# A histogram by matmul with its two one-hots exchanged: 25 block columns as the weight, 128 place columns as the data

## The chip, the cores and the metric

The kernel runs on one core of one Trainium2 chip. The metric is the device time of one execution in microseconds (us), the median of several runs; less is better. The engines named below are PE (TensorE: matmuls; PEld are its weight loads), DVE (VectorE), ACT (ScalarE), POOL (GpSimd) and SP (SyncE, which issues most transfers).

## The reference

A graph attention layer and a mixture-of-experts layer over 3125 nodes of 256 features, with 50000 edges:

```python
qkv = x @ Wqkv + bqkv                       # x layer-normed, 3125 nodes
s, t = (edge_index[0], edge_index[1])       # 50000 edges
compat = einsum((q[s]*SCALE + ea@Wq_rpe), (k[t] + ea@Wk_rpe))
attn = segment_softmax(compat, s, n)
out = segment_sum(v[t] * attn, s, n)        # x = x + out
...                                          # then top-2 of 8 experts, 256 -> 512 -> 256, on every node
```

The kernel first sorts the edges by their source node `s`, so that each softmax segment lies together. This case is about the counting at the start of that sort.

## The kernel before

**Layout of the edges.** Edge e sits on partition e // 392: 128 partitions with 392 columns each. A source node number is split in a block (s >> 7, one of NB = 25) and a place in the block (s & 127). The block one-hots of all edges are built first, on DVE: `hiA[partition, block, column]` in bf16 (L636). In memory two neighbouring blocks of one column are 392 elements (784 bytes) apart.

**Pass 1, the histogram (L639 to L658, L1349 to L1358).** The 392 columns go in NBATCH = 49 batches of TB = 8. For each batch DVE writes the place one-hot `loB[k]`, [128 partitions, 128 places, 8 columns] in bf16 (L642), in two buffers in turn; two neighbouring places of one column are 16 bytes apart. PE then issues 8 matmuls that all accumulate in `bank[7]` (PSUM), one for each column: weight `loB[k][:, :, j]` (128 columns), data the 25 columns of `hiA` for that edge column. After 392 of them, `bank[7][place, block]` holds how many edges each node has. The helper `batches` writes batches 0, 1 and 48 out in line; the other 46 are run by a hardware loop of two batches a turn (23 turns), in which the column of `hiA` comes from the loop register. DVE builds batch i only after the semaphore `hist` says that batch i-2 has been used.

**From counts to places (L654 to L675).** DVE rounds the counts up to groups (`full_i`, `tot`), PE sums them over places with two fp32 matmuls (`ones` and `upper`, L1362, L1363), and DVE makes each node's first slot (`cnt[0]`).

**Pass 2 (from L709 on DVE, L1388 on PE, L1178 on ACT, L531 on POOL).** For each of the 49 batches again: `onehot`, 8 matmuls `tile_counts` (L1394), 8 transposes of `loB` (L1398), ACT's copy `loBT` (L1196), 16 matmuls `spread_sources` (L1406), 8 fp32 matmuls `look_up` (L1416), then the positions `pos` on DVE (L752). With `pos` and the record `recb` POOL sends 8 scatters for each batch (L539) to `sorted_edges`. Before its first scatter POOL also waits for `pad_done`: 48 transfers (L395, L396) by SP's queue that fill `sorted_edges` with padding, issued during the histogram. The attention part starts when all 392 scatters have landed (`after_sort`).

The order on each engine is the order in the code; no scheduler changes it.

Of the kernel before, what the change touches and what calls it, by code (L numbers as in the profile page):

```python
# [5 lines left out]
P = 128  # L6
ALU = mybir.AluOpType
# [31 lines left out]
def gnn_ffn(nc, x, src, dst, edge_attr, Wqkv, bqkv, Wk_rpe, bk_rpe, Wq_rpe, bq_rpe,  # L39
# [12 lines left out]
    KV = KW + DIM  # L52
    KD = DIM // P
    NX, _, HID = W1.shape
    MH = HID // P


    NB = -(-N // P)
# [5 lines left out]
    TB = 8  # L64
    NBATCH = -(-E // (EP * TB))
# [7 lines left out]
    G = 4  # L73
# [51 lines left out]
    with ExitStack() as ctx:  # L125
        where = [ctx]

        def sb(name, shape, dt=F32):
            return where[0].enter_context(nc.sbuf_tensor(name, shape, dt))

        def sem(name):
            return ctx.enter_context(nc.semaphore(name))

        bank = [ctx.enter_context(nc.psum_tensor(f"bank{n}", [P, 512], F32)) for n in range(8)]


        ident = sb("ident", [P, P])
# [26 lines left out]
        hiA = sb("hiA", [EP, NB, EC], BF16)  # L164
        loB = [sb(f"loB{n}", [EP, P, TB], BF16) for n in range(2)]
        lo_no = sb("lo_no", [EP, P, TB], BF16)
        loBT = [sb(f"loBT{n}", [P, TB, P]) for n in range(2)]
        cnt = [sb(f"cnt{n}", [P, TB, NB]) for n in range(2)]
        picked = sb("picked", [EP, TB, NB])
# [13 lines left out]
        full_i = sb("full_i", [P, NB], I32)  # L183
# [117 lines left out]
        yg = [acc[:, n * CC * DIM:(n + 1) * CC * DIM].rearrange("p (q d) -> p q d", q=CB) for n in range(2)]  # L301
        ffn.close()

        names = """past_end in_src in_x in_ea in_w in_small consts identb_ready a_ready lo_ready onehot hist full tot_sb base_mm chain
            base_ready blk_ready pad_ready pad_done lnchain normed xT_done xT_copied qkv_done table_ready
            kv_stored moments loB_ready loB_used sbc_done loBT_ready cnt_ready lk_done within_ready
            pos_chain pos_ready recb_ready scat0 scat1 rec_ready0 rec_ready1 rec_ready2 rec_ready3
# [8 lines left out]
        S = {n: sem(n) for n in names}  # L316
# [6 lines left out]
        def batches(engine, body):  # L323

            body(0, 0)
            body(1, 1)
            with engine.Fori(2, NBATCH - 1, 2) as i:
                body(i, 0)
                body(i + 1, 1)
            body(NBATCH - 1, 0)  # L330
# [274 lines left out]
        def _(dve):  # L605
            V = nc.vector
# [44 lines left out]


            dve.wait_ge(S["hist"], NBATCH)
            V.tensor_scalar(full_i[:, :], bank[7][:, 0:NB], float(G - 1), None, ALU.add).then_inc(S["full"], 1)  # L654
            dve.wait_ge(S["full"], 1)
            V.tensor_scalar(full_i[:, :], full_i[:, :], GROW, GROW, ALU.logical_shift_right, ALU.logical_shift_left).then_inc(S["full"], 1)
            dve.wait_ge(S["full"], 2)
# [684 lines left out]
        def _(pe):  # L1342
            T = nc.tensor
# [5 lines left out]
            def histogram(i, k):  # L1349
                pe.wait_ge(S["onehot"], i + 1)  # L1350
                for j in range(TB):
                    mm = T.matmul(bank[7][:, 0:NB], loB[k][:, :, j],  # L1352
                                  hiA[:, :, bass.ds(i * TB + j, 1)].rearrange("p n a -> p (n a)"),
                                  start=(isinstance(i, int) and i == 0 and j == 0),
                                  stop=(isinstance(i, int) and i == NBATCH - 1 and j == TB - 1), skip_group_check=True)
                mm.then_inc(S["hist"], 1)

            batches(pe, histogram)  # L1358
            pe.wait_ge(S["consts"], 9)
            pe.wait_ge(S["tot_sb"], 1)  # L1360

            T.matmul(bank[7][:, 64:64 + NB], ones[:, :], tot[:, :], start=True, stop=True, skip_group_check=True)  # L1362
# [290 lines left out]
```

## Time and profile before

| | |
|---|---|
| median of 3 runs | 1963.36 us (1961.98 to 1964.62) |
| the profiled execution | 1961.78 us, with a span of 1960.0 us |
| histogram, first to last matmul (L1352) | 19.8 to 81.5 us |
| counts to places, first tiles of pass 2 | 81.5 to 96.2 us |
| scatters of the sort (L539) | 96.2 to 620 us |
| attention groups | 620 to about 1500 us |
| routing, experts, output | about 1500 to 1960 us |

The span runs from the first to the last instruction in the profile; 1.8 us of the profiled execution's time lie outside it. Busy times of PE are modelled from the records, so they say when PE was at work and not how well.

### The profile page before, as it was taken

Reading aid. Unit: us, or ns where it says so; the run is one execution under the profiler, and the core shown is the slowest. Engines: PE = TensorE matmul, PEld = TensorE weight load, DVE = VectorE, ACT = ScalarE, POOL = GpSimd, SP = SyncE. Lnnn points to the kernel's source line nnn. Section 1 sums busy time; section 2 is a strip of 40 time slices with the busy share of each in tenths; the row PEclk is TensorE's granted clock in tenths of the full one; section 3 lists DMA queues with packets and bytes.
Section 4 is the critical chain, followed back from the end, with each engine's and each line's share of the span. In section 5 each row is a group of like instructions: output and inputs, shape, how many; then the busy total and the mean of one; then the engine's idle time right before and its main releaser. Section 6 shows DMA issues by size and latency. Waiting matters only on the chain.

```text
span 1960.0 us, 41151 instructions
## 1 busy us (share of the span) xinstructions
PE 1470.5 (75%) x9029; PEld 1120.1 (57%) x9030; DVE 1301.4 (66%) x4361; ACT 666.0 (34%) x2265; POOL 1102.9 (56%) x1111
## 2 busy tenths in 40 slices
PE   5877877777873788888888888888875343999991
PEld 4756656656662666666666666666654242656560
DVE  6566666656665788888888888888776773444444
ACT  4333232322322444444444444444332111222220
POOL 1077777777777666666666666676552554121210
PEclk9976666666665999999999999999998556999996
DMA  9911111111112666666666666666995322111116
GB/s 263 349 34 33 37 32 33 38 32 33 38 32 73 175 175 172 172 172 173 173 172 170 171 175 173 166 179 166 150 149 89 137 77 98 57 57 56 58 49 207
DMA packets 142323, 235.10 MB, mean 120 GB/s; under 512 B 53045, under 2 KB 99770, under 8 KB 141914
## 3 DMA queue, kind: packets, MB, share of 16 engines
q0 software_dynamic: 53776, 155.75, 30.8%
q1 hardware_dynamic: 88522, 79.06, 13.9%
q8 instruction: 10, 0.16, 0.0%
q14 instruction: 15, 0.12, 0.0%
HBM read 180.79 MB, written 53.92 MB: 120 GB/s over the span
## 4 chain that ended last, share of the span: by engine, by line
PE 32%; issue 20%; DVE 19%; POOL 12%; DMA 8%; ACT 5%; DVEq 3%; ACTq 0%; POOLq 0%; SPq 0%
POOL sorted_edges L539 11%; PE bank L1594 6%; PE bank L1610 5%; PE bank L1480 5%; PE bank L1477 5%; DVE cc L835 4%; PE bank L1474 4%; DMA kv<-kv_table,rec 3%; ACT ke L1251 3%; DMA sorted_edges<-recb,pos 3%; PE bank L1352 3%; DVEq L882 2%; DVE prod L829 2%; DVE same L739 2%; PE bank L1487 2%
## 5 line engine op out<-in xcount | busy, mean ns | idle before, releaser
L557 POOL DMA_INDIRECT kv<-kv_table,rec x564 | 564.6, 1001 | 301.1 <-issue 249.1
L539 POOL DMA_INDIRECT sorted_edges<-recb,pos x392 | 400.9, 1023 | 211.7 <-issue 116.0
L1510 PE MATMUL bank<-wv,ohw 128*128 128x272 f32 x1128 | 298.9, 408 | 1.5 <-DVE wv L876 1.5
L1510 PEld LDWEIGHTS bank<-wv,ohw 128*128 128x128 f32 x1128 | 204.2, 191 | 39.1 <-DVE wv L876 1.6
L1251 ACT ACTIVATE ke<-bank 128x256 f32<-128x256 f32 x282 | 92.9, 381 | 375.1 <-PE bank L1480 375.1
L1474 PE MATMUL bank<-Wrpe,eaT 116*128 116x256 bf16 x564 | 111.0, 279 | 116.7 <-issue 85.0
L600 POOL DMA_INDIRECT expert_results<-yt,dest x57 | 54.4, 955 | 224.2 <-DVE yt L1101 224.2
L876 DVE TENSOR_TENSOR wv<-kv,wv 128x1024 f32<-128x1024 f32 x141 | 172.9, 1226 | 0.0
L1477 PE MATMUL bank<-q_tab,ohT 128*128 x846 | 142.1, 276 | 0.0
L1480 PE MATMUL bank<-kv,identb 128*128 128x256 bf16 x846 | 141.4, 277 | 0.0
L1416 PEld LDWEIGHTS bank<-cnt,loBT 128*128 128x128 f32 x784 | 130.4, 260 | 9.2 <-issue 9.1
L829 DVE TENSOR_TENSOR prod<-bank,ke 128x256 f32<-128x256 f32 x282 | 106.4, 419 | 43.9 <-ACT ke L1251 43.8
L1416 PE MATMUL bank<-cnt,loBT 128*128 128x25 f32 x784 | 134.5, 328 | 0.3 <-DVE cnt L719 0.2
L1474 PEld LDWEIGHTS bank<-Wrpe,eaT 116*128 116x128 bf16 x564 | 44.5, 99 | 146.4 <-issue 141.9
L1594 PE MATMUL bank<-W1s,xtT 128*128 x228 | 115.4, 629 | 15.4 <-issue 8.2
L726 DVE TENSOR_TENSOR eres<-ea_raw,recb 128x144 f32<-128x144 bf16 (+1 forms) x49 | 15.1, 308 | 157.5 <-ACT recb L1187 157.5
L739 DVE SCALAR_TENSOR_TENSOR same<-bank,s_f,lower 128x128 bf16<-128x128 f32 x392 | 110.0, 345 | 0.0
L1610 PE MATMUL bank<-W2s,hidT 128*128 x456 | 108.2, 380 | 0.9 <-DVE hidT L1094 0.9
L1394 PE MATMUL bank<-hiA,loB 128*128 (+1 forms) x392 | 54.4, 243 | 69.6 <-DVE loB L642 69.5
L870 DVE TENSOR_TENSOR diff<-cc,bank 128x64 f32<-128x64 f32 x141 | 31.1, 221 | 112.0 <-PE bank L1497 112.0
L1089 DVE TENSOR_TENSOR hsum<-bank,b1s 128x512 f32<-128x512 f32 x57 | 39.4, 692 | 95.4 <-PE bank L1594 95.4
L1325 ACT ACTIVATE hid<-hsum 128x512 f32<-128x512 f32 x57 | 35.9, 629 | 189.6 <-DVE hsum L1089 189.6
(243 smaller groups left out, 3174.3 us busy)
## 6 DMA issues: line engine op xcount, KB each, us to landing
sorted_edges<-padrec SPq DMA_DIRECT2D x47, 366.0 KB
rec<-sorted_edges SPq DMA_DIRECT2D x141, 122.0 KB
kv<-kv_table,rec POOLq DMA_INDIRECT x564
xt<-routed_rows SPq DMA_DIRECT2D x57, 129.0 KB, 2.1
acc<-expert_results SPq DMA_DIRECT2D x5, 1280.0 KB, 7.1
sorted_edges<-recb,pos POOLq DMA_INDIRECT x392, 2.2
W1s<-in_L_ffn_W SPq DMA_DIRECT2D x2, 2048.0 KB, 15.3
W2s<-in_L_ffn_W SPq DMA_DIRECT2D x4, 1024.0 KB, 9.5
```

The source lines that it names most:

```text
L539: nc.gpsimd.indirect_dma_start(rec_dram, bass.IndirectOffsetOnAxis(pos[k][:, j:j + 1], 0), recb[k][:, j, :], None).then_inc(S[f"scat{k}"], 16)
L557: nc.gpsimd.indirect_dma_start(kv[k][:, j, :], None, kv_dram, bass.IndirectOffsetOnAxis(rec[k][:, j, F_T:F_T + 1].bitcast(I32), 0)).then_i ...
L739: V.scalar_tensor_tensor(same[:, j, :], bank[4 + j // 4][0:EP, (j % 4) * P:(j % 4) * P + EP], col, lower[0:EP, 0:EP], ALU.is_equal, ALU.mu ...
L876: V.tensor_tensor(wv[k % 2][:, :, :, 0:DV], kv[k][:, :, KW:KV].rearrange("p j (h d) -> p j h d", d=DV), wv[k % 2][:, :, :, DV:DVA].to_broa ...
L1251: ins = A.activation(ke[:, 2 * a:2 * a + 2, :], bank[3 + a][:, :].rearrange("p (j c) -> p j c", c=2 * DH)[:, :, DH:2 * DH], ACT.Copy)
L1416: mm = T.matmul(bank[6][0:EP, j * NB:(j + 1) * NB], loBT[k][:, j, 0:EP], cnt[k][:, j, :], start=True, stop=True, skip_group_check=True)
L1474: T.matmul(o[:, j, :], eaT[k % 2][:, (2 * n + j) * P:(2 * n + j + 1) * P], Wrpe[:, :], start=(j == 0), stop=False, skip_group_check=True)
L1477: T.matmul(o[:, :, 0:DH], ohT[k % 2][:, :], q_tab[:, bass.ds(here, 1), a, :].to_broadcast([P, 2, DH]), start=False, stop=False, skip_group ...
L1480: mm = T.matmul(o[:, :, DH:2 * DH], identb[:, :], kv[k][:, pair, 0:KW].bitcast(BF16)[:, :, a * DH:(a + 1) * DH], start=False, stop=(a == P ...
L1510: mm = T.matmul(bank[7][:, 0:AW], oh32[k][:, :], wv[k % 2][:, j, :, :].rearrange("p h d -> p (h d)"), start=(j == 0), stop=(j == G - 1))
L1594: mm = T.matmul(bank[1 + k][:, :], xtT[k][:, a, :], W1s[:, a, bass.ds(ex * HID, HID)], start=(a == 0), stop=(a == KD - 1))
L1610: mm = T.matmul(bank[5 + k][:, 0:DIM], hidT[k][:, m * P:(m + 1) * P], W2s[:, m, bass.ds(ex * DIM, DIM)], start=(m == 0), stop=(m == MH - 1))
```

## The change

The two operands of the histogram's matmul change places. The block one-hot's 25 columns are now the weight, and the 128 columns of `loB[k]` the data; the result lies the other way round, `bank[7][block, place]`. After the last matmul DVE copies these 25 x 128 counts to a new tile `histT`, PE transposes them once with `ident` to columns 192 to 216 of the same bank, and DVE goes on from there. Pass 2 and all the rest are as before.

```diff
+        histT = sb("histT", [NB, P])
...
             dve.wait_ge(S["hist"], NBATCH)
-            V.tensor_scalar(full_i[:, :], bank[7][:, 0:NB], float(G - 1), None, ALU.add).then_inc(S["full"], 1)
+            V.tensor_copy(histT[:, :], bank[7][0:NB, 0:P]).then_inc(S["hist_copied"], 1)
+            dve.wait_ge(S["hist"], NBATCH + 1)
+            V.tensor_scalar(full_i[:, :], bank[7][:, 192:192 + NB], float(G - 1), None, ALU.add).then_inc(S["full"], 1)
...
             def histogram(i, k):
                 pe.wait_ge(S["onehot"], i + 1)
                 for j in range(TB):
-                    mm = T.matmul(bank[7][:, 0:NB], loB[k][:, :, j],
-                                  hiA[:, :, bass.ds(i * TB + j, 1)].rearrange("p n a -> p (n a)"),
-                                  start=(isinstance(i, int) and i == 0 and j == 0),
+                    mm = T.matmul(bank[7][0:NB, 0:P], hiA[:, :, bass.ds(i * TB + j, 1)].rearrange("p n a -> p (n a)"),
+                                  loB[k][:, :, j], start=(isinstance(i, int) and i == 0 and j == 0),
                                   stop=(isinstance(i, int) and i == NBATCH - 1 and j == TB - 1), skip_group_check=True)
                 mm.then_inc(S["hist"], 1)

             batches(pe, histogram)
             pe.wait_ge(S["consts"], 9)
+            pe.wait_ge(S["hist_copied"], 1)
+            T.transpose(bank[7][:, 192:192 + NB], histT[:, :], ident[0:NB, 0:NB]).then_inc(S["hist"], 1)
             pe.wait_ge(S["tot_sb"], 1)
```

On PE, the second batch inside the histogram's loop and the loop's end, before. A row reads line, operation, result <- data, weight; `ISA` is the register instruction that works out the address of the column of `hiA`.

```order
L1350 REGISTER_ALU
L1352 ISA [waits onehot]
L1352 MATMUL bank7<-hiA,loB1 128x25
L1352 ISA
L1352 MATMUL bank7<-hiA,loB1 128x25
...
L1352 MATMUL bank7<-hiA,loB1 128x25
L327 REGISTER_ALU
L327 COMPARE_AND_BRANCH
```

The same place in the changed kernel:

```order
L1353 REGISTER_ALU
L1356 ISA [waits onehot]
L1356 MATMUL bank7<-loB1,hiA 25x128
L1356 ISA
L1356 MATMUL bank7<-loB1,hiA 25x128
...
L1356 MATMUL bank7<-loB1,hiA 25x128
L328 REGISTER_ALU
L328 COMPARE_AND_BRANCH
```

There is still one register instruction ahead of each matmul, and the same two at the loop's end; only the operands and the shape have changed.

On PE again, the end of the histogram and the matmuls after it, before:

```order
L1352 MATMUL bank7<-hiA,loB0 128x25 [waits onehot]
L1352 MATMUL bank7<-hiA,loB0 128x25 x7
L1362 MATMUL bank7<-tot,ones 128x25 [waits tot_sb,consts]
L1363 MATMUL bank7<-tot,upper 128x25
L1373 MATMUL bank3<-ident,xl 128x128 [waits base_ready,normed,identb_ready,in_w]
```

And in the changed kernel:

```order
L1356 MATMUL bank7<-loB0,hiA 25x128 [waits onehot]
L1356 MATMUL bank7<-loB0,hiA 25x128 x7
L1364 MATMUL bank7<-ident,histT 128x25 [waits hist_copied,consts]
L1367 MATMUL bank7<-tot,ones 128x25 [waits tot_sb]
L1368 MATMUL bank7<-tot,upper 128x25
```

One transpose (L1364) has come in between, which waits for a DVE copy that DVE starts after the last histogram matmul.

## Rows read from the trace of the kernel before

**Rows 1.** Busy us and instructions of each engine in two stretches.
```profile
core 0: us, PE busy (x) PEld busy (x) DVE busy (x) ACT busy (x) POOL busy (x), PEclk, DMA share, GB/s
19.80:81.50 61.70, 53.44 (x392) 49.04 (x392) 32.91 (x49) 35.77 (x107) 0.00 (x0) 1.00 1.01 331
96.20:620.00 523.80, 393.38 (x2436) 309.50 (x2434) 333.69 (x1574) 157.37 (x531) 400.19 (x392) 0.62 0.12 34
```

**Rows 2.** Timeline around the first scatter: start, us, engine, line, operation, idle before.
```profile
95.13 0.17 DVE L752 TENSOR_TENSOR pos<-prior,within 128x8 int32<-128x8 f32 x1
96.22 1.14 POOL L539 DMA_INDIRECT sorted_edges<-recb,pos  x1 [88.08 <-DVE pos L752]
```

**Rows 3.** The scatters' line: durations in ns, then idle us before them and times.
```profile
L539 POOL DMA_INDIRECT sorted_edges<-recb,pos x392: 954/958/4336, 96.2 to 619.8; - x196
...
  issue: 116.0, 366
  DVE pos L752: 95.1, 24
```

**Rows 4.** Timeline of the histogram: its first two batches, two turns of the loop, its end.
```profile
19.79 1.12 PEld L1352 LDWEIGHTS bank<-hiA,loB 128*128 128x128 bf16 x16 [19.47 <-DVE hiA L636]
...
75.93 2.24 PE L1352 MATMUL bank<-hiA,loB 128*128 x16 [0.35 <-issue]
...
78.33 0.69 DVE L642 TENSOR_TENSOR loB<-lo_no,srcb 128x1024 bf16<-128x1024 bf16 x1 [0.41 <-PE bank L1352]
...
78.52 2.93 PE L1352 MATMUL bank<-hiA,loB 128*128 x24 [0.35 <-issue]
```

**Rows 5.** The histogram's line; PEldq is PE's sequencer.
```profile
L1352 PEld LDWEIGHTS bank<-hiA,loB x392: 140/144/175, 19.8 to 81.2; 128*128 128x128 bf16 x196
L1352 PE MATMUL bank<-hiA,loB x392: 217/244/250, 19.8 to 81.2; 128*128 x184, 128*128 128x25 bf16 x12
L1352 PEldq FUSED_REGOPS  x368: 46/46/46, 21.4 to 80.4; - x184
```

**Rows 6.** Timeline: the 16 matmuls of L1406, at three times in pass 2.
```profile
88.47 1.91 PE L1406 MATMUL bank<-identb,srcb 128*128 128x128 bf16 x16
...
98.55 1.06 PE L1406 MATMUL bank<-identb,srcb 128*128 128x128 bf16 x16
...
143.63 1.96 PEld L1406 LDWEIGHTS bank<-identb,srcb 128*128 x16 [0.82 <-issue]
```

**Rows 7.** Two lines of the attention part: weight load and matmul of each.
```profile
L1461 PEld LDWEIGHTS bank<-identb,new x141: 85/85/88, 625.8 to 1486.7; 128*16 128x16 bf16 x141
L1461 PE MATMUL bank<-identb,new x141: 222/223/276, 625.8 to 1486.7; 128*16 128x128 bf16 x141
...
L1496 PEld LDWEIGHTS bank<-ident,segm x141: 132/133/178, 641.5 to 1503.0; 16*128 16x128 f32 x141
L1496 PE MATMUL bank<-ident,segm x141: 202/230/285, 641.5 to 1503.1; 16*128 16x16 f32 x141
```

**Rows 8.** Timeline from counts to places, and two rows of pass 2.
```profile
81.49 0.18 DVE L654 TENSOR_SCALAR full_i<-bank 128x25 int32<-128x25 f32 x1 [1.09 <-PE bank L1352]
...
81.92 0.18 DVE L658 CAST tot<-full_i 128x25 f32<-128x25 int32 x1
...
82.25 0.59 PE L1362 MATMUL bank<-tot,ones 128*128 128x25 f32 x2 [0.80 <-DVE tot L658]
...
86.58 0.66 PE L1373 MATMUL bank<-ident,xl 128*128 128x128 f32 x2 [3.31 <-DVE xl L689]
...
98.82 0.42 DVE L697 TENSOR_TENSOR kvrow<-bank,bias 128x256 f32<-128x256 f32 x1 [1.62 <-PE bank L1380]
```

**Rows 9.** The transfers queued behind the padding, their size, and when DMA falls idle.
```profile
80.47 4.65 SPq L398 DMA_DIRECT2D W1s<-in_L_ffn_W  x2
...
W1s<-in_L_ffn_W SPq DMA_DIRECT2D x2, 2048.0 KB, 15.3
...
94.00:96.00 2.00, 2.00 (x18) 1.71 (x18) 1.65 (x8) 0.49 (x1) 0.00 (x0) 1.00 0.38 135
```

More of the change, by code:

```diff
@@ L302, in gnn_ffn @@
         ffn.close()
-        names = """past_end in_src in_x in_ea in_w in_small consts identb_ready a_ready lo_ready onehot hist full tot_sb base_mm chain
+        names = """past_end in_src in_x in_ea in_w in_small consts identb_ready a_ready lo_ready onehot hist hist_copied full tot_sb base_mm chain
             base_ready blk_ready pad_ready pad_done lnchain normed xT_done xT_copied qkv_done table_ready
```

## The prediction

> **What bounds the kernel now.** I read the busy time by stretch first, because the change touches only the first 4% of the span. During the histogram PE is busy 53.44 of 61.70 us and DVE 32.91; after it come 524 us of scatters, in which POOL is busy 400.19 us and PE's work varies [rows 1]. Next, the timeline where the two meet: `pos` of the first batch ends at 95.30 us and POOL's first scatter starts at 96.22, with DVE's `pos` as its releaser [rows 2]. Then the scatters' own line: 392 of them, 958 ns each; idle before them is 116.0 us of issue, 0.3 each, and 95.1 us of waiting for `pos`, of which 88.08 is that first wait, so 7.0 us over 23 others, again 0.3 each [rows 2, 3]. POOL therefore runs at its own pace from the first scatter to the last. So a shift of the first `pos` moves the first scatter and, us for us, the end of the kernel, and nothing that PE does faster or slower inside pass 2 counts. The question is how much later or sooner the first `pos` comes.
>
> **What bounds the histogram.** Its timeline is regular: one turn of the loop, two batches, is 16 matmuls in 2.24 us and then 0.35 us of issue, 2.59 us [rows 4]. DVE's `onehot` takes 0.69 us and waits 0.41 us for PE, so DVE is not the bound. For PE there are two candidates, the data path and the sequencer. The first two batches, written out in line, do the same 16 matmuls with weight loads that span 1.12 us: (1.12 - 0.14) / 15 = 65 ns apart. In the loop they are (2.24 - 0.24) / 15 = 133 ns apart. The shapes are equal; what the loop adds is one register instruction per matmul (368 of them, 8 for each of the 46 batches, 46 ns long) [rows 4, 5]. So the loop is bound by PE's sequencer at some 125 to 133 ns a matmul, and the width of weight and data does not set it. Does it matter that the register now addresses the weight and not the data? L1406 has just that, a weight at a loop register's address: at 143.63 its 16 weight loads span 1.96 us; the last takes some 0.1 of it (0.085 and 0.144 in [rows 5, 7]), so (1.96 - 0.1) / 15 = 124 ns [rows 6]. The same pace.
>
> **The change part by part.**
>
> *The 46 batches in the loop (368 matmuls).* The turn of 2.59 us stays as long as one matmul takes PE's array less than 2.59 / 16 = 162 ns. The weight load gets narrower, which gains nothing. The data grow from 25 to 128 columns. What do 128 bf16 columns cost here? The 16 matmuls of L1406 have that width, side by side in memory: at 98.55 us they span 1.06 us, of which the last is 0.22 [rows 6, 7], so 56 ns each, and at 88.47 us 1.91 us, of which the last is about 0.3 at this slower pace, so 107 ns each. That is 128 columns at 2.4 and at 1.2 GHz, though the column of granted clock shows 1.00 for the histogram [rows 1]. The histogram lies before the rise. 107 is under 162.
>
> But `loB`'s columns are not side by side; they are 16 bytes apart, and the trace has no 128-column data of that kind, so I bound it. Below: 56 ns. Above: `hiA` is read 25 columns, 784 bytes apart, within a matmul of 65 ns, so at most 2.6 ns a column and 333 ns for 128. Between them, the ends of pairs: the matmul ends after its weight load's end by 223 - 85 = 138 ns for 128 plain columns and by 230 - 133 = 97 for 16 fp32 ones [rows 7], by 244 - 144 = 100 (plus some 7 ns between the two starts) for the 25 of `hiA` [rows 5]. If plain bf16 columns cost 0.42 ns and fp32 twice that, both cases of rows 7 leave a base of 84 to 85, and `hiA`'s 25 columns cost 107 - 85 = 22 ns: 0.88 ns each, 112 for 128. These ends are modelled, so this is a weak row, but it is the nearest. I take 107 to 112 ns: hidden in the loop, cost 0.
>
> *The three batches in line (24 matmuls).* Here there is no register instruction, and the pace goes from 65 to 107 ns: 8 x 42 = 0.34 us each. Batch 0 holds back the `onehot` of batch 2 and the loop's start; batch 48 ends the histogram. Batch 1 lies beside DVE's work on batch 2. On the path: 2 x 0.34 = +0.7 us.
>
> *The transposition at the end.* DVE's copy of 128 fp32 columns out of PSUM: between 0.18 (25 columns) and 0.42 (256), by proportion 0.18 + 0.24 x 103/231 = 0.29. From DVE's end to PE: 82.25 - 82.10 = 0.15. One fp32 transpose: half of the pair's 0.66, up to 0.44 when alone; above, 0.59, a whole fp32 matmul of two passes. Back to DVE: 81.49 - 81.45 = 0.04 [rows 4, 8]. Sum 0.29 + 0.15 + 0.44 + 0.04 = +0.92 us (0.7 to 1.1). Queued behind on PE are the two fp32 matmuls and all of pass 2, which waited for these counts anyway; `tot`, `cnt`, POOL's first scatter come late by the same 0.9.
>
> *The clock.* With 128 columns in 125 ns instead of 25, PE's array has more to do, and the clock may be at 2.4 GHz when the histogram ends and not only at 98 us. On the path after the histogram the fp32 matmuls (0.59 + 0.60, by half), the new transpose and the first 8 of `loB` (from 107 to some 60 ns each) would shorten by about 0.8 us together. I count half of it, -0.4.
>
> *Sum:* 0 + 0.7 + 0.92 - 0.4 = +1.2 us, ends -0.1 and +2.0. On the profiled execution's 1961.78 us that is 1963.0; on the median, 1.6 us higher and what is measured against, 1963.36 + 1.2 = 1964.6 us. The measurement tells about 0.2% (3.9 us) from no change, so this is "same".
>
> **A rule against the change.** The row: no row shows what 128 columns 16 bytes apart cost; my middle value says twice the plain price at 2.4 GHz. By the Trainium skill (Advanced Engine Details and Errata, section Memory Cachelines) SBUF reads that stay within one 16-byte line keep full rate, it takes two hits on a line to hide the memory's latency, and an access that goes to another line each time pays a penalty. In `loB` each column is a line of its own, and the change makes PE read 128 of them as data per matmul instead of 25. With a penalty up to three times the plain 0.42 ns the sum stays as it is; above that the slower rival below decides.
>
> **The rivals.**
>
> *Faster: the weight load, not the sequencer, sets the loop.* For it: the weight load of 144 ns is longer than the spacing, and PEld is busy 49.04 us of 61.70 [rows 1, 5]. Against it: the same loads go 65 ns apart in line. If so, the 25-column load frees the loop down to the data's 107 ns: 16 x (133 - 107) = 0.42 us a turn, x 23 = 9.6 us, less 1.6: 1955 us. It would be real only while something else does not hold the first scatter: the padding. `W1s`, 2 x 2 MB, is queued behind it from 80.47 us, and DMA falls idle near 94.8 us [rows 9]; 4.2 MB at 331 GB/s [rows 1] is 12.7 us, so the padding is through by about 82 us at the earliest. A gain up to 9 us is possible, one of 14 is not. Chance 0.08.
>
> *Slower: data 16 bytes apart cost more than 162 ns.* For it: the rule above, and that a weight load of `loB` takes 144 ns, where the bf16 one of 16 plain columns takes 85 [rows 5, 7]. Against it: the 0.88 ns of `hiA`. The point from which it decides is 162 / 128 = 1.27 ns a column. At 2.6 ns a turn is 16 x 0.333 = 5.33 us, +2.74 x 23 = 63 us; two batches in line add 16 x 0.268 = 4.3, the end 0.9: 2032 us. Halfway, at 1.9 ns (243 ns), it is 1.30 x 23 + 16 x 0.178 + 0.9 = 34 us: 1997 us. So anything between 1966 and 2032. Chance 0.17.
>
> *The shift does not arrive.* 0.9 us pass between `pos` and the first scatter where later ones start at POOL's pace; if POOL is held by something else there, +1.2 becomes 0: 1963.4 us. It is the same verdict, chance 0.1 inside the 0.75 of the forecast's side.
>
> **How the numbers follow.** No measurable change 0.75; faster 0.08; slower 0.17. The forecast's own range is 1962 to 1967. With the faster rival's middle taken in and the slower one's near end, 1957 to 1970 leaves out most of the 0.17 and a part of the 0.08: 8 in 10.
>
> **What will show it.** In the profile after: a loop turn of 2.59 us with one register instruction per matmul (right) or above it, with the data's spacing as the bound (second rival), or below it (first rival); the batches in line at 107 ns; a copy of 0.3 and a transpose of 0.4 us ahead of `full_i`; the first scatter near 97.4 us; 523.6 us from there to the last scatter, as now. I am wrong if the loop's turn changes, or if scatters stop being issued at POOL's own pace.

## The result: slower by 28 us, where no change was forecast

| | median | runs | lowest to highest |
|---|---|---|---|
| before | 1962.68 us | 4 | 1961.98 to 1964.62 |
| after | 1990.89 us | 4 | 1988.24 to 1992.46 |

The ratio after to before is 1.0141, interval 1.0123 to 1.0158: slower by 28.2 us. The forecast was 1964.6 us, in a range of 1957 to 1970. What came is the slower rival: data columns 16 bytes apart cost more than 162 ns a matmul. Its decision point was 1.27 ns a column; the chip takes 1.77.

Busy time by stretch in the profile of the changed kernel; the columns are those of [rows 1].

```profile
core 0: us, PE busy (x) PEld busy (x) DVE busy (x) ACT busy (x) POOL busy (x), PEclk, DMA share, GB/s
19.80:109.10 89.30, 89.28 (x392) 48.33 (x392) 33.02 (x48) 35.69 (x107) 0.00 (x0) 1.00 0.84 282
109.10:124.60 15.50, 10.84 (x73) 9.63 (x73) 10.37 (x52) 3.68 (x12) 0.00 (x0) 1.00 0.01 2
124.60:648.00 523.40, 392.95 (x2436) 310.22 (x2434) 334.07 (x1574) 157.39 (x531) 399.80 (x392) 0.63 0.11 34
```

The histogram takes 89.30 us instead of 61.70, and PE is busy in all of it but 0.02 us, where 8 us were free before [rows 1]. The stretch of the scatters is as long as it was, with the same work in it. The histogram's line, as in [rows 5]:

```profile
L1356 PEld LDWEIGHTS bank<-loB,hiA x392: 123/123/138, 19.8 to 108.5; 128*25 x184, 128*25 128x25 bf16 x12
L1356 PE MATMUL bank<-loB,hiA x392: 387/405/409, 19.8 to 108.8; 128*25 128x128 bf16 x196
L1356 PEldq FUSED_REGOPS  x368: 46/46/46, 22.7 to 105.5; - x184
who waited for it (us, times):
  DVE loB L643: 53.4, 47
  DVE histT L655: 2.9, 1
```

The first and the last of 392 matmuls start at 19.8 and 108.8 us: 89.0 / 391 = 228 ns apart. The register instructions are still there, 46 ns each. The weight load got 21 ns shorter, but the matmul's own row went from 244 to 405 ns. DVE waited for PE 47 times, 1.14 us on average. The timeline in three places, in the form of [rows 4, 8]: the loop, from the histogram's end to the places, and the first scatter.

```profile
54.62 11.78 PE L1356 MATMUL bank<-loB,hiA 128*25 128x128 bf16 x51
54.73 0.69 DVE L643 TENSOR_TENSOR loB<-lo_no,srcb 128x1024 bf16<-128x1024 bf16 x1 [1.12 <-PE bank L1356]
...
56.55 0.69 DVE L643 TENSOR_TENSOR loB<-lo_no,srcb 128x1024 bf16<-128x1024 bf16 x1 [1.14 <-PE bank L1356]
...
109.20 0.28 DVE L655 COPY histT<-bank 25x128 f32<-25x128 f32 x1 [2.95 <-PE bank L1356]
...
109.62 0.27 PE L1364 MATMUL bank<-ident,histT 25*128 25x25 f32 x1 [0.46 <-DVE histT L655]
...
109.93 0.18 DVE L657 TENSOR_SCALAR full_i<-bank 128x25 int32<-128x25 f32 x1 [0.45 <-PE bank L1364]
...
116.86 1.91 PE L1411 MATMUL bank<-identb,srcb 128*128 128x128 bf16 x16
...
124.61 1.14 POOL L540 DMA_INDIRECT sorted_edges<-recb,pos  x1 [116.47 <-DVE pos L755]
```

DVE's one-hots start 1.82 us apart, so a loop turn is 3.64 us (16 x 228 ns) and PE runs 51 matmuls through without a gap; the 0.35 us of issue between turns [rows 4] is hidden now. DVE's waits for PE, 0.41 us in [rows 4] and 0.80 before the turn's other one-hot, became 1.12 and 1.14. The balance:

| place | before | after | difference |
|---|---|---|---|
| DVE starts after the last histogram matmul | 81.49 | 109.20 | +27.71 |
| `full_i` starts (copy and transpose between) | 81.49 | 109.93 | +28.44 |
| first scatter starts | 96.22 | 124.61 | +28.39 |
| first to last scatter | 523.6 | 523.2 | -0.4 |
| span | 1960.0 | 1989.1 | +29.1 |

Of the 28.4 us, 27.7 are made in the histogram and 0.7 by the transposition, and they arrive at the end about one to one. The scatters' line, as in [rows 3]:

```profile
L540 POOL DMA_INDIRECT sorted_edges<-recb,pos x392: 954/958/4036, 124.6 to 647.8; - x196
...
  issue: 116.3, 367
```

### The profile page after: what moved, and what is told of

Its sections match the earlier page's. It is cut to its first block, busy times and chain, and to the rows that moved or that the text cites. A ratio compares the mean times of both kernels' runs of the same rounds, so it can differ in the third digit from the quotient of the medians.

```text
span 1989.1 us, 41154 instructions
## 1 busy us (share of the span) xinstructions
PE 1510.5 (76%) x9030; PEld 1122.1 (56%) x9031; DVE 1303.5 (66%) x4362; ACT 666.2 (33%) x2265; POOL 1105.3 (56%) x1111
## 4 chain that ended last, share of the span: by engine, by line
PE 34%; issue 19%; DVE 18%; POOL 12%; DMA 8%; ACT 5%; DVEq 3%; ACTq 0%; POOLq 0%; SPq 0%
POOL sorted_edges L540 11%; PE bank L1599 6%; PE bank L1615 5%; PE bank L1485 5%; PE bank L1482 5%; PE bank L1356 4%; DVE cc L838 4%; PE bank L1479 4%; DMA kv<-kv_table,rec 4%; ACT ke L1254 3%; DMA sorted_edges<-recb,pos 3%; DVEq L885 2%; DVE prod L832 2%; DVE same L742 2%; PE bank L1492 2%
## 5 line engine op out<-in xcount | busy, mean ns | idle before, releaser
L1399 PE MATMUL bank<-hiA,loB 128*128 (+1 forms) x392 | 54.1, 243 | 68.9 <-DVE loB L643 68.7
L1356 PE MATMUL bank<-loB,hiA 128*25 128x128 bf16 x392 | 89.3, 406 | 19.8 <-DVE loB L643 19.8
L643 DVE TENSOR_TENSOR loB<-lo_no,srcb 128x1024 bf16<-128x1024 bf16 x98 | 67.5, 689 | 53.4 <-PE bank L1356 53.4
```

Of the source, the lines that this page charges most:

```text
L1356: mm = T.matmul(bank[7][0:NB, 0:P], hiA[:, :, bass.ds(i * TB + j, 1)].rearrange("p n a -> p (n a)"), loB[k][:, :, j], start=(isinstance(i, ...
```

## The experiments

What had to be told apart: that the step between data columns sets 228 ns (A); that a narrow weight load no longer goes beside the matmul before it (B); that 128 columns run in lowered clock (C); that the register's address costs more on the weight (R). The data tell A from all others if `loB` is laid out otherwise and nothing else changes.

| run | median us (runs) | before on that chip (runs) | ratio (interval) |
|---|---|---|---|
| e1_swap_plain | 1991.46 (4) | 1962.17 (9) | 1.0152 (1.0136 to 1.0167) |
| e2_before_inline | 1952.73 (5) | 1962.17 (9) | 0.9952 (0.9938 to 0.9965) |
| e3_swap_inline | 1990.04 (4) | 1962.17 (9) | 1.0142 (1.0126 to 1.0157) |
| e4_probe | 2099.28 (1) | | |
| e5_swap_step8 | 1963.39 (11) | 1962.72 (21) | 1.0000 (0.9990 to 1.0010) |
| e6_swap_step4 | 1963.68 (11) | 1962.72 (21) | 1.0004 (0.9994 to 1.0013) |
| e7b_swap_plain_pass1 | 1968.26 (6) | 1961.94 (9) | 1.0031 (1.0018 to 1.0043) |
| e8_swap_step8_inline | 1953.94 (4) | 1962.72 (21) | 0.9955 (0.9940 to 0.9971) |

e4 ran once, and only distances inside its trace are used.

**The swap with `loB` side by side (e1).** The changed kernel with another layout of `loB`:

```diff
-        loB = [sb(f"loB{n}", [EP, P, TB], BF16) for n in range(2)]
-        lo_no = sb("lo_no", [EP, P, TB], BF16)
+        loB = [sb(f"loB{n}", [EP, TB, P], BF16) for n in range(2)]
+        lo_no = sb("lo_no", [EP, TB, P], BF16)
...
-                                       cols.unsqueeze(1).to_broadcast([EP, P, TB]), ALU.is_equal)
+                                       cols.unsqueeze(2).to_broadcast([EP, TB, P]), ALU.is_equal)
...
-                                  loB[k][:, :, j], start=...
+                                  loB[k][:, j, :], start=...
```

> The changed kernel with `loB` and `lo_no` laid out [partition, column of the batch, place], so that the 128 places of one column lie side by side. Theory A (the data's stride: each data column in a 16-byte line of its own costs PE 1.78 ns): the matmuls go back to the sequencer's 124 ns in the loop and 107 or less in line; a loop turn of 2.6 to 2.9 us (DVE's one-hot may get slower in this layout and then sets it), total 1962 to 1972 us. Theory B (the weight load of 25 columns 784 bytes apart takes 121 ns and does not overlap the matmul before it, 107 + 121 = 228): `hiA` is as before, so the spacing stays 228 ns and the total near 1991 us.

Its total is no better than that of the change, and yet the histogram is fast again. Its matmuls, two turns' rows of the timeline and the scatters:

```profile
L1356 PE MATMUL bank<-loB,hiA x392: 278/304/314, 20.4 to 86.0; 128*25 128x128 bf16 x196
...
59.64 2.36 DVE L643 TENSOR_TENSOR loB<-lo_no,srcb 128x1024 bf16<-128x1024 bf16 x2 [0.36 <-PE bank L1356]
...
61.01 2.32 PE L1356 MATMUL bank<-loB,hiA 128*25 128x128 bf16 x16 [0.41 <-DVE loB L643]
...
L540 POOL DMA_INDIRECT sorted_edges<-recb,pos x392: 954/959/4337, 102.5 to 649.9; - x196
```

The last histogram matmul starts at 86.0 us and not at 108.8: with the data's step gone, 22.8 us of the delay go, although weight and data are still exchanged. That is for A. But the new layout took something from DVE: one `onehot` takes some 1.2 us and not 0.69 (two in 2.36), so DVE sets the turn, 2.36 + 0.36 = 2.72 us. And `onehot` is used again in pass 2: from the first scatter to the last it is now 649.9 - 102.5 = 547.4 us instead of 523.6. The 23.8 us lost there are 0.49 for each of the 49 batches, close to the 0.53 by which one `onehot` is longer. Whether that is its cause, e7b asks below.

**Batches in line (e2 on before, e3 on after).** All 49 histogram batches on PE are written out, without the loop and its register instructions:

```diff
-            batches(pe, histogram)
+            for i in range(NBATCH):
+                histogram(i, i % 2)
```

> The kernel before, with all 49 histogram batches of PE written out in line instead of 46 of them in a hardware loop, so no register instruction stands between matmuls (DVE keeps its loop). Theory S (PE's sequencer set the loop's pace before): spacing 63 ns, DVE's one-hot and the handover set the pace, 1.6 to 2.2 us for two batches, the histogram ends near 60 to 72 us; the padding's transfers then hold the first scatter at some 88 to 91 us, total 5 to 8 us less than before, about 1956 us. Theory W (the weight load of 144 ns set it): no change, 1963 us.

> The changed kernel with all 49 histogram batches of PE in line, without register instructions. If PE's data path sets the pace at 228 ns (theories A and B alike), nothing moves: spacing 228 ns, total near 1991 us. If it were the register that now addresses the weight which costs (theory R), the spacing falls to about 107 ns and the total to 1956 to 1964 us.

In before it gives 9.4 us. Its timeline at the histogram's end, at the first `pos` and at the first scatter; then that line's row and one of its waits:

```profile
55.44 2.15 DVE L642 TENSOR_TENSOR loB<-lo_no,srcb 128x1024 bf16<-128x1024 bf16 x3 [0.17 <-PE bank L1352]
...
58.36 0.19 DVE L654 TENSOR_SCALAR full_i<-bank 128x25 int32<-128x25 f32 x1 [0.77 <-PE bank L1352]
...
77.75 0.17 DVE L752 TENSOR_TENSOR pos<-prior,within 128x8 int32<-128x8 f32 x1
...
87.90 1.14 POOL L539 DMA_INDIRECT sorted_edges<-recb,pos  x1 [79.75 <-DMA sorted_edges<-padrec]
...
L539 POOL DMA_INDIRECT sorted_edges<-recb,pos x392: 954/958/4124, 87.9 to 610.1; - x196
...
  DMA sorted_edges<-padrec: 79.8, 1
```

Three one-hots in 2.15 us are 0.72 each, with 0.69 of DVE's work in them: the histogram is now bound by DVE, and ends at 58.36 us instead of 81.49. So PE's sequencer did set its pace before. Of the 23.1 us only 8.3 reach the first scatter (96.22 to 87.90), because the padding's DMA releases it and no longer `pos`, which is there at 77.75. In the changed kernel the same edit does nothing:

```profile
L1356 PE MATMUL bank<-loB,hiA x392: 387/406/410, 19.8 to 108.8; 128*25 128x128 bf16 x196
...
  DVE loB L643: 53.5, 47
```

The same start, end and waits as with the loop. With a static address on the weight and no register instruction the pace is still 228 ns. R has fallen: what holds PE is its weight or its data path, and not its sequencer.

**Each operand by itself (e4).** Behind the histogram, groups of 16 matmuls are added whose results nothing reads, in 16 forms and then all of them once more; all the work of the kernel is still done besides, so the total says nothing. Two of the forms:

```diff
+            for n in range(16):
+                T.matmul(bank[6][0:25, 0:128], identb[:, 0:NB], loB[0][:, :, n % TB], start=True, stop=True, ...)
+            for n in range(16):
+                T.matmul(bank[6][0:25, 0:128], identb[:, 0:NB], hiA[:, :, :].rearrange("p n c -> p (n c)")[:, n:n + 509:4], ...)
```

> The changed kernel with groups of 16 extra matmuls right after the histogram, into unused PSUM, each group with another pair of weight and data (their results are not used), once as they come and once after a row of fp32 matmuls that should lift the clock. Only the spacing within each group counts. Theory A: 128 data columns 16 bytes apart cost 228 ns with a plain weight as with `hiA` as weight, and `hiA` as weight with plain data costs 107 ns at 1.2 GHz or 56 at 2.4; bf16 strides of 2, 4 and 8 bytes cost as plain or rise in proportion, strides of 16, 32 and 64 bytes are alike. Theory B: `hiA` as weight costs 228 with plain data too, and a plain weight with 16-byte data costs 107. Theory C (the cost is 2 cycles of the lowered clock a column): the 228 ns falls to 107 once the clock is up; under A it stays 228 at either clock.

The timeline of the groups: start, us of all 16, line, data and weight by name (the data stand first).

```profile
108.99 3.83 PE L1366 MATMUL bank<-loB,hiA 128*25 128x128 bf16 x16
...
112.64 3.81 PE L1368 MATMUL bank<-loB,identb 128*25 128x128 bf16 x16
...
116.27 1.88 PE L1370 MATMUL bank<-identb,hiA 128*25 128x128 bf16 x16
...
118.08 1.16 PE L1372 MATMUL bank<-hiA,loB 128*128 128x25 bf16 x16
...
119.09 0.92 PE L1374 MATMUL bank<-hiA,identb 128*128 128x25 bf16 x16
...
123.04 1.11 PE L1380 MATMUL bank<-hiA,identb 128*25 128x128 bf16 x16
...
123.99 2.03 PE L1382 MATMUL bank<-hiA,identb 128*25 128x128 bf16 x16
...
125.83 3.81 PE L1384 MATMUL bank<-hiA,identb 128*25 128x128 bf16 x16
...
129.47 3.89 PE L1386 MATMUL bank<-hiA,identb 128*25 128x128 bf16 x16
...
133.18 3.65 PE L1388 MATMUL bank<-hiA,identb 128*25 128x128 bf16 x16
...
170.85 3.81 PE L1402 MATMUL bank<-loB,identb 128*25 128x128 bf16 x16
174.48 1.88 PE L1404 MATMUL bank<-identb,hiA 128*25 128x128 bf16 x16
...
183.96 3.81 PE L1418 MATMUL bank<-hiA,identb 128*25 128x128 bf16 x16
```

A group's us less the row's duration of one matmul, divided by 15, is the spacing; for L1366 that is (3.83 - 0.41) / 15 = 228 ns. Where the first step or two of a group are uneven, the table has the usual step between two starts.

| line | weight | data | ns apart |
|---|---|---|---|
| L1366 | `hiA`, 25, 784 B apart | `loB`, 128, 16 B apart (the change) | 228 |
| L1368 | 25 side by side | `loB`, 128, 16 B apart | 227 |
| L1370 | `hiA`, 25, 784 B apart | 128 side by side | 107 |
| L1372 | `loB`, 128, 16 B apart | `hiA`, 25, 784 B apart (before) | 60 |
| L1374 | 128 side by side | `hiA`, 25, 784 B apart | 47 |
| L1380 | 25 side by side | 128, 4 B apart | 58 |
| L1382 | 25 side by side | 128, 8 B apart | 116 |
| L1384 | 25 side by side | 128, 16 B apart | 227 |
| L1386 | 25 side by side | 128, 32 B apart | 232 |
| L1388 | 25 side by side | 128, 64 B apart | 217 |

With plain data the change's weight goes at 107 ns (L1370), with a plain weight its data still take 227 (L1368): B has fallen, A is shown with everything else equal. The later pass over the same groups, from 167 us on, gives the same spacings for the spaced data, although the granted clock goes back and forth between its two levels there (columns as in [rows 1]):

```profile
170.90:174.40 3.50, 3.50 (x17) 1.87 (x16) 0.00 (x0) 0.00 (x0) 0.00 (x0) 0.50 0.00 0
184.00:187.50 3.50, 3.50 (x18) 1.77 (x16) 0.00 (x0) 0.00 (x0) 0.00 (x0) 1.00 0.00 0
```

At a step of 16 bytes L1402 goes at 227 ns with 0.50 granted (1.2 GHz), L1418 at 227 with 1.00 (2.4 GHz). Plain data do follow the level (107 ns at 1.2 GHz, L1404; 56 at 2.4, as in [rows 6]). So a data path held by this step doesn't speed up with the clock: C has fallen. The trace's record of the clock has its first entry at 122.7 us; ahead of it the column reads 1.00 although plain data go at 107 ns (L1370). So the 1.00 in the rows of the histogram says nothing of its level either.

The prices from 8 bytes on fit one number. At 16 bytes a column costs 227 / 128 = 1.77 ns, at 8 bytes 0.91 (two in 16 bytes: 1.81), at 32 bytes 1.81, at 64 bytes 1.70. So PE seems to get a new 16 bytes of a partition about every 1.8 ns. The 58 ns at 4 bytes (2.4 GHz) fit that too, but plain data take nearly as long (56), so there it needn't be what holds. fp32 data bear it out: L1392, L1394 and L1396, with steps of 8, 16 and 32 bytes, take 114, 227 and 232 ns for a pass over 128 columns. And `hiA`, 25 columns far apart, takes 47 ns once the weight is quick to load (L1374), so at most 1.88 ns a column; 25 x 1.8 = 45 fits, though no group shows that the data and not the weight set the 47. With `loB` as the weight that is hidden under the load's 60 ns (L1372).

**The swap with a smaller step (e5, e6).** If A is the whole cause, the swap with `loB`'s places 8 or 4 bytes apart is as fast as before, provided that DVE keeps its 0.69 us:

```diff
+        W = 4
-        loB = [sb(f"loB{n}", [EP, P, TB], BF16) for n in range(2)]
+        loB = [sb(f"loB{n}", [EP, TB // W, P, W], BF16) for n in range(2)]
...
-                                       cols.unsqueeze(1).to_broadcast([EP, P, TB]), ALU.is_equal)
+                                       cols.rearrange("p (a w) -> p a w", w=W).unsqueeze(2).to_broadcast([EP, TB // W, P, W]), ALU.is_equal)
...
-                                  loB[k][:, :, j], start=...
+                                  loB[k][:, j // W, :, j % W], start=...
```

W is 4 in e5 and 2 in e6.

> The changed kernel with `loB` laid out [partition, pair of halves, place, 4 columns], so that the places of one column lie 8 bytes apart and not 16. By the probe 128 such data columns take PE 116 ns, just under the 124 ns of the sequencer. If the stride of the data alone made the change slow, the loop's turn is back at 2.6 us, the three batches in line go at 116 ns, and the total is what my sum gave for a hidden data path: 1962 to 1966 us. If DVE's one-hot gets slower with 4 adjacent columns instead of 8, its 0.69 us shows it. If anything else of the exchange cost (the narrow weight, the PSUM region of 25 partitions), the turn stays above 2.6.

> The same with 2 adjacent columns, places 4 bytes apart. The probe gave 58 ns for 128 such columns after the clock had risen and about 107 is expected at 1.2 GHz. Theory A: like the 8-byte step, 1962 to 1966 us, unless DVE's one-hot leaves its fast pace, which in pass 2 costs 49 times its excess (in the plain layout 0.53 us each, 24 us in all).

The timeline of e5 in the loop, at the histogram's end and at the first scatter; under it the scatters' line:

```profile
76.36 2.30 PE L1357 MATMUL bank<-loB,hiA 128*25 128x128 bf16 x16 [0.29 <-issue]
77.72 0.69 DVE L644 TENSOR_TENSOR loB<-lo_no,srcb 128x1024 bf16<-128x1024 bf16 x1 [0.79 <-PE bank L1357]
...
82.34 0.28 DVE L656 COPY histT<-bank 25x128 f32<-25x128 f32 x1 [1.46 <-PE bank L1357]
...
97.59 1.14 POOL L541 DMA_INDIRECT sorted_edges<-recb,pos  x1 [89.09 <-DVE pos L756]
...
L541 POOL DMA_INDIRECT sorted_edges<-recb,pos x392: 955/962/4006, 97.6 to 620.6; - x196
```

A turn is 2.30 + 0.29 = 2.59 us, as in [rows 4], with the register now on the weight; the first scatter comes at 97.59 us. In e6 it comes at 97.4, the time of the forecast. Both medians lie within 0.1% of before, with intervals of 0.1% on either side. This is the kernel that the prediction described, and its cost is in line with the +1.2 us forecast, which is too small to be told from nothing.

**Side by side in pass 1 alone (e7b).** e1's layout for the histogram only, and the old one for pass 2. Tiles of its own for it (run e7, without a result) have no room: 672 bytes of a partition are left where the next tensor needs 1536. So e7b uses memory that the kernel has anyway. A DVE copy of 1.06 us makes the numbers for it.

```diff
+            lo_no1 = loBT[1][:, 0:4, :].bitcast(BF16).rearrange("p a (b c) -> p (a b) c", c=P)
+            V.tensor_copy(lo_no1, lo_no[:, :, :].rearrange("p l t -> p t l")).then_inc(S["lo_ready"], 1)
```

> The changed kernel with the plain layout (places side by side) in the histogram only, in the same memory; pass 2 writes and reads `loB` as the changed kernel does. One DVE copy of the place numbers ahead of pass 1 is added (1 to 1.5 us). In the first plain-layout run the first scatter came at 102.5 us and 23.8 us more were lost between first and last scatter. If that second part came of the plain layout in pass 2 (49 slower one-hots, 0.53 us each), it goes: first scatter near 104 us, 523.6 us from first to last scatter, total near 1970 us. If it had another cause, the total stays near 1991 us.

```profile
60.62 2.36 DVE L654 TENSOR_TENSOR loB<-loBT,srcb 128x1024 bf16<-128x1024 bf16 x2 [0.36 <-PE bank L1362]
...
L540 POOL DMA_INDIRECT sorted_edges<-recb,pos x392: 954/959/4337, 102.7 to 626.6; - x196
```

The histogram's one-hots are as slow as in e1 (the timeline's row), and the scatters' line starts as late, but it takes 523.9 us again: the 23.8 us of e1 are gone. So it was the layout in pass 2 that lengthened each batch. Two things of pass 2 changed with it, DVE's writing and PE's reading, and PE's did not get slower: its matmuls with `loB` as the weight (L1399, the 368 of the loop) keep it busy 50.5 us in e1 and 52.2 in the changed kernel. What a longer `onehot` does to POOL, the scatters' line over the batches after the first shows, e1 first and the changed kernel under it:

```profile
L540 POOL DMA_INDIRECT sorted_edges<-recb,pos x384 | 416.8, 1085 | 121.4 <-issue 114.4 <-DVE pos L755 7.0
L540 POOL DMA_INDIRECT sorted_edges<-recb,pos x384 | 392.5, 1022 | 121.5 <-issue 114.1 <-DVE pos L755 6.7 <-DVE recb L734 0.6
```

POOL waits no longer; its scatters themselves take 24.3 us more. In the timeline the long one of a batch is the scatter that starts just after a `onehot`, in the kernel before and in e1:

```profile
140.46 0.69 DVE L642 TENSOR_TENSOR loB<-lo_no,srcb 128x1024 bf16<-128x1024 bf16 x1
140.51 1.46 POOL L539 DMA_INDIRECT sorted_edges<-recb,pos  x1 [0.30 <-issue]
...
204.76 1.22 DVE L643 TENSOR_TENSOR loB<-lo_no,srcb 128x1024 bf16<-128x1024 bf16 x1
204.82 2.00 POOL L540 DMA_INDIRECT sorted_edges<-recb,pos  x1 [0.30 <-issue]
```

A scatter beside no `onehot` takes 0.96 us. So the one beside it is held up by 0.50 us before and by 1.04 in e1, 0.54 more. Why a scatter can't get on beside this DVE instruction no run shows.

**Step 8 and in line (e8).** The edits of e5 and e2 together.

> The 8-byte layout and all 49 histogram batches in line on PE. Spacing 116 ns, 0.93 us for a batch plus the handover, so PE and DVE go at 0.95 to 1.15 us a batch and the histogram ends at 67 to 76 us; the padding then holds the first scatter at 87.9 us as in the kernel before with its batches in line, and the 0.9 us of the transposition are hidden: total 1952 to 1954 us. Were the padding not what held it there, the total would be 1 to 10 us above that.

The matmuls of a batch go 116 ns apart, 126 on average with the handovers ((68.9 - 19.8) / 391), to the histogram's end at 69.22 us; the first `pos` is at 82.80, and the first scatter at 87.84 has the padding's DMA as its releaser, as in e2. Both reach the same first scatter, and their ratios to before have intervals that overlap. The transposition is free behind the padding. So with PE's histogram in line the two ways round can't be told apart (e2 and e8), and both beat the kernel before and the changed one.

## Why the prediction was wrong

**The scatters pass a shift on, us for us: right.** 28.39 us at the first scatter, 28.2 in the medians. The sentence that PE's speed in pass 2 doesn't count wasn't tested by itself. But "POOL runs at its own pace" was wrong in part, without a cost to this forecast: a scatter beside DVE's `onehot` takes 1.46 us and not 0.96, one in each batch, some 24 us over the 49. The median of 958 ns [rows 3] hides it; the mean of 1.02 us (400.19 / 392) [rows 1] shows it. That is why e1's 0.53 us more of `onehot` came out at the end as 0.49 per batch.

**The loop was bound by PE's sequencer, and the register costs the same on the weight: right.** e2 takes the instructions away and the histogram falls to DVE's pace; e5 keeps the turn of 2.59 us with the register on the weight.

**"128 and 16 bytes apart: 107 to 112 ns": the step that failed.** The measured spacing is 228, so the loop's term, put at 0, was (3.64 - 2.59) x 23 = 24.2 us. It was taken from 0.88 ns a column for `hiA`, read off the ends of matmuls, which the profile models; for data in 16-byte pieces of their own the groups of e4 show 1.7 to 1.8 ns. `hiA`'s 25 columns are through in at most 47 ns, and their price didn't show in before because the spacing of 60 to 65 ns is longer. The honest bounds from spacings alone were 56 and 333 ns, with the decision point of 162 between them. The row that chose had been called weak, yet the rival got 0.17, not something near a half, and the range ended at 1970. The rule named in the prediction (the Trainium skill, Advanced Engine Details and Errata, section Memory Cachelines) speaks against this change: an access that goes to another 16-byte line each time pays a penalty. The trace agrees, with 227 ns against 56 to 107. It asks for at least two hits on a line, and with just two (8 bytes) the runs still measure 116 ns, against 58 with four (4 bytes) at 2.4 GHz.

**The rival's own sum: right once its price is put in.** (3.64 - 2.59) x 23 + 16 x 0.163 + 0.73 = 27.5 us, and 28.8 with the third batch in line counted too; 28.4 came at the first scatter. The 392 matmuls in all give the same: 89.30 - 61.70 = 27.6, and 0.73.

**The batches in line: +0.34 us each was the price of plain data.** It is 8 x (228 - 65) = 1.3 us here, and now batch 1 counts too, because PE hardly waits for DVE (0.02 us idle in the histogram).

**The transposition: +0.92 forecast, +0.73 measured.** The copy is 0.28 (0.29), the way to PE 0.14 (0.15), the transpose 0.27 (0.44), back to DVE 0.04 (0.04). It is the lone small fp32 transpose that I had too long.

**The clock: -0.4 forecast, nothing came.** PE was busy in all 89 us before, and L1411's 16 matmuls still take 1.91 us right after it, as in the first line of [rows 6]. In e8 something did: right after its histogram the fp32 pair of `ones` takes 0.40 us, where it takes 0.62 in the changed kernel. What makes the difference no run here shows.

**The padding.** "By about 82 us at the earliest" was too early: in e2 and e8 it holds the first scatter until 87.9. The sum behind it took for granted that `W1s` moves only once the padding has landed, which no row shows. A gain of about 9 us was the ceiling, and e2 has reached it (8.3 us at the first scatter, 9.4 in the medians).

## What to carry to other kernels

Before swapping the operands of a matmul, look at the step between the columns of each: an operand with spaced columns belongs on the weight side (60 ns here for 128 columns 16 bytes apart, against 228 as data), or its layout is changed so that the step as data is 4 bytes, or 8 where 116 ns stay hidden, after asking which other engines write it. Where a bound has its two ends on either side of the point that decides, and only a modelled end chooses between them, the chance of the other case is near a half. And where short matmuls in a loop each have a register instruction, write them in line: 9.4 us here, up to the next releaser.

## What the runs showed of the hardware

- 128 bf16 data columns take PE 116 ns at a step of 8 bytes, 227 at 16, and no more beyond (232 at 32, 217 at 64): about 1.8 ns for each 16-byte piece of a partition. At 16 bytes that is the same at both levels of the clock. Steps of 4 bytes cost as little as plain data, 58 ns at 2.4 GHz. As weight the same `loB` goes at 60 ns.
- The profile's matmul duration doesn't tell it: worked out from modelled ends, `hiA`'s 25 columns looked like 22 ns, where 25 x 1.8 is 45 and e4 has 47 as the upper bound. Spacings between starts tell it, if nothing else holds the spacing.
- DVE's comparison of 128x1024 bf16 takes 0.69 us if the broadcast operand's innermost axis holds 2, 4 or 8 different neighbours, and 1.22 if it repeats one element.
- A scatter that POOL starts just after such a comparison takes 1.46 us (2.00 beside the slow one), and 0.96 otherwise.
- In a loop in which a register instruction works out one operand's address for each matmul, matmuls go 124 to 133 ns apart, on weight or data; in line those of the kernel before go 60 to 65 ns apart.
